# A mixture-of-experts tail with GpSimd splitting the gates and a first layer moved ahead, and a path walk with three jumps in place of four

**Trace summary.** The page is one execution under the profiler, slowest core; times in us unless marked ns, Lnnn a source line. Parts: engine busy times, 40 slices in busy tenths (PEclk is TensorE's granted clock), DMA queues, the critical chain, the costliest instruction groups (busy, mean ns, idle before and its releaser), DMA issues.

```text
span 109.7 us, 2203 instructions; the slowest of 8 cores (107.6 to 109.7 us)
## 1 busy us (share of the span) xinstructions
PE 81.2 (74%) x582; PEld 59.3 (54%) x582; DVE 93.4 (85%) x566; ACT 64.0 (58%) x124; POOL 41.6 (38%) x84
## 2 busy tenths in 40 slices
PE   3889933169129997949663999598998975999960
PEld 3778833069125664617552997483744543656730
DVE  5478761999999999999999888768599999987991
ACT  0747659497477355699992000218399995796500
POOL 7568619810006830003300695002007746043700
PEclk9999995556955799999999589959999999999997
DMA  2937933749100000000000000000000000000005
GB/s 60 260 63 202 273 51 45 66 97 293 48 6 0 0 0 3 0 0 6 0 4 6 2 0 6 0 0 0 6 0 0 0 3 0 0 0 0 0 6 191
DMA packets 9280, 4.66 MB, mean 42 GB/s; under 512 B 4154, under 2 KB 9220, under 8 KB 9268
## 3 DMA queue, kind: packets, MB, share of 16 engines
q1 hardware_dynamic: 7716, 3.53, 13.8%
q10 hardware_dynamic: 1392, 0.85, 2.7%
q0 software_dynamic: 160, 0.14, 0.9%
HBM read 3.70 MB, written 0.79 MB: 41 GB/s over the span
## 4 chain that ended last, share of the span: by engine, by line
DVE 50%; PE 34%; DMA 8%; issue 4%; ACT 1%; DVEq 1%
PE bank L984 10%; DVE arena L1171 10%; DVE arena L1184 8%; PE bank L1036 8%; DVE arena L1181 6%; DVE DF L1153 4%; DVE LF L1158 4%; DVE xt L1387 4%; DMA ct<-ctx 3%; PE bank L752 3%; DMA Dall<-lane_rows 3%; DVE junk L1253 3%; DMA lane_rows<-dist 2%; PE bank L784 2%; PE bank L930 2%
## 5 line engine op out<-in xcount | busy, mean ns | idle before, releaser
L1181 DVE TENSOR_TENSOR_SCAN arena<-arena,Dall 128x33 f32<-128x33 f32 x70 | 15.4, 219 | 3.0 <-DMA Dall<-lane_rows 3.0
L412 POOL TENSOR_TENSOR Dall<-turned,Dall 128x512 f16<-128x512 f32 x9 | 10.4, 1159 | 15.4 <-ACT turned L725 15.4
L1036 PE MATMUL bank<-w,Dall 128*128 128x256 f16 x108 | 14.0, 273 | 2.6 <-DVE xt L1387 2.1
L752 PE MATMUL bank<-ident,ones 128*128 128x128 f32 x68 | 11.9, 318 | 3.5 <-POOL ones L360 1.8
L1171 DVE TENSOR_TENSOR arena<-arena 128x32 f32<-128x32 f32 x70 | 13.9, 198 | 0.0
L879 PE MATMUL bank<-DF,gather 128*128 128x128 f16 x64 | 10.1, 231 | 4.8 <-DVE LF L1158 4.8
L1036 PEld LDWEIGHTS bank<-w,Dall 128*128 128x128 f16 x108 | 9.6, 97 | 6.9 <-DVE xt L1387 2.8
L1387 DVE SCALAR_TENSOR_TENSOR xt<-bank,gout,xt 128x256 f32<-128x256 f32 x32 | 13.0, 474 | 0.1
L984 PE MATMUL bank<-xT,w 128*128 128x512 f16 x54 | 12.7, 380 | 0.3 <-ACT xT L520 0.3
L752 PEld LDWEIGHTS bank<-ident,ones 128*128 128x128 f32 x68 | 10.5, 224 | 4.0 <-POOL ones L360 1.8
L879 PEld LDWEIGHTS bank<-DF,gather 128*128 128x128 f16 x64 | 6.7, 106 | 7.8 <-DVE DF L1153 5.4
(11 more groups left out here) (263 smaller groups left out, 204.9 us busy)
## 6 DMA issues: line engine op xcount, KB each, us to landing
w1f<-L_ffn_rW SPq DMA_DIRECT2D x2, 512.0 KB, 9.2
w2f<-L_ffn_rW SPq DMA_DIRECT2D x1, 1024.0 KB, 7.1
xt<-x SPq DMA_DIRECT2D x4, 128.0 KB, 4.2
ct<-ctx ACTq DMA_DIRECT2D x4, 128.0 KB, 4.4
out<-xt SPq DMA_DIRECT2D x2, 128.0 KB, 1.8
out<-xt ACTq DMA_DIRECT2D x2, 128.0 KB, 1.8
lane_rows<-dist SPq DMA_DIRECT2D x3, 64.0 KB, 3.0
w1f<-L_ffn_sW SPq DMA_DIRECT2D x1, 128.0 KB, 7.3
```

The costliest lines, as they stand in the source:

```text
L412: return nc.gpsimd.tensor_tensor(o, whole, high, ALU.subtract)
L752: nc.tensor.matmul(o, ones[:, :], ident[:, :], start=True, stop=True)
L1036: mm = nc.tensor.matmul(pY[s][k], halves[:, s % 3, a, S * k:S * k + S], w2[:, b, expert[s], :], start=(k % 2 == 0 and (a, b) == (0, 0)), s ...
L1181: nc.vector.tensor_tensor_scan(R[:, t + 1, :], M[:, t, :], Dall[:, t, :], BIG, ALU.min, ALU.add).then_inc(costs, 1)
```

**Old kernel.**

| | us |
|---|---|
| median of three runs | 110.86 |
| the profiled execution | 111.52 |
| span of its slowest core | 109.7 |
| spans of the eight cores | 107.6 to 109.7 |
| TensorE busy (582 instructions) | 81.2 |
| VectorE busy (566) | 93.4 |
| ScalarE busy (124) | 64.0 |
| GpSimd busy (84) | 41.6 |

**Task.**

```python
def _align_one(small, large):                      # 128 x 256 each, 32 batches
    D = _pairwise_euclidean(small, large)
    R = _dtw_cost(D)                               # the 128 x 128 table of costs
    i_idx, j_idx, valid = _backtrack(R, T_small, T_large)
    contrib = small[i_idx] * valid[:, None]
    return jnp.zeros((T_large, d)).at[j_idx].add(contrib)

x = x + jnp.tanh(g_xattn[0]) * vmap(_align_one)(ctx_1024, _layernorm(x))
X = _layernorm(x)
shared = silu(X @ sW1 + sb1) @ sW2 + sb2
activation = sqrt(softplus(X @ routing_W.T + expert_bias))
top_vals, top_idx = top_k(activation, 2)           # 2 of 8 experts
combine = sum(one_hot(top_idx, 8) * top_vals[..., None], axis=-2)
hdn = silu(einsum('nd,edh->enh', X, rW1) + rb1)
y = einsum('enh,ehd->end', hdn, rW2) + rb2
x = x + jnp.tanh(g_ffn[0]) * (shared + einsum('ne,end->nd', combine, y))
```

**Change tried.** The walk: `V` of the fourth jump is no longer formed. A group's first row takes its other end from the next group's last row: a fifth placing matrix, made ahead of the loop, puts it there. `VB` has four columns, five matmuls form `pSpan`, and the first mask's comparison reads PSUM.

The tail: GpSimd takes the root before its first low half; it forms the three parts of the gates after its third low half; VectorE forms the gates after three normalisations and makes two more ahead of the first gathering; TensorE issues a sixth first layer ahead of the second layers.

```diff
-        place_row = sb("place_row", [P, GROUP, P], F16)
+        place_row = sb("place_row", [P, GROUP + 1, P], F16)
...
-        VB = sb("VB", [P, GROUP + 1, B], F16)
+        VB = sb("VB", [P, GROUP, B], F16)
...
             low(jumps[:, 2:GROUP, 1:S], code[:, 2:GROUP, 1:S], code[:, 2:GROUP, 0:S - 1]).then_inc(jumps_r, 1)
-            jump(0)
...
-            low_halves(0)
             pool.wait_ge(sort_r, B)
             nc.gpsimd.tensor_tensor(root[:, :, :], sorted_sp[:, :, 0:2].rearrange("p k a -> p a k"), half[:, 0:2 * B].rearrange("p (a k) -> p a k", a=2),
                                     ALU.pow).then_inc(pw, 1)
-            for s in range(1, NE):
+            low_halves(0)
+            pool.wait_ge(rt, 2)
+            low_halves(1)
+            low_halves(2)
+            nc.gpsimd.tensor_copy(cfb[:, :, 2:5, :], gate[:, :, :].unsqueeze(2).to_broadcast([P, B, 3, E])).then_inc(parts_r, 1)
+            pool.wait_ge(parts_r, 1)
+            nc.gpsimd.tensor_tensor(res[:, :, :], gate[:, :, :], cfb[:, :, 2, :], ALU.subtract).then_inc(parts_r, 1)
+            pool.wait_ge(parts_r, 2)
+            nc.gpsimd.tensor_copy(cfb[:, :, 1:6:4, :], res[:, :, :].unsqueeze(2).to_broadcast([P, B, 2, E])).then_inc(parts_r, 1)
+            pool.wait_ge(parts_r, 3)
+            nc.gpsimd.tensor_tensor(res2[:, :, :], res[:, :, :], cfb[:, :, 1, :], ALU.subtract).then_inc(parts_r, 1)
+            pool.wait_ge(parts_r, 4)
+            nc.gpsimd.tensor_copy(cfb[:, :, 0, :], res2[:, :, :]).then_inc(parts_r, 1)
+            for s in range(3, NE):
                 low_halves(s)
...
             pe.wait_ge(vb_r, 1)
-            for r in range(GROUP):
-                mm = nc.tensor.matmul(pSpan, place_row[:, r, :], VB[:, r:r + 2, :], start=(r == 0), stop=(r == GROUP - 1))
-            mm.then_inc(span_ps, 1)
+            for r in range(1, GROUP):
+                nc.tensor.matmul(pSpan, place_row[:, r, :], VB[:, r - 1:r + 1, :], start=(r == 1), stop=False, skip_group_check=True)
+            nc.tensor.matmul(pSpan[:, B:2 * B], place_row[:, 0, :], VB[:, 0, :], start=False, stop=False, skip_group_check=True)
+
+            nc.tensor.matmul(pSpan[:, 0:B], place_row[:, GROUP, :], VB[:, GROUP - 1, :], start=False, stop=True,
+                             skip_group_check=True).then_inc(span_ps, 1)
             raise_clock(4, bank[5][:, 128:256])
...
             hidden(4)
+            hidden(HOLD)
             pe.wait_ge(w2l_r, 2)
...
                 if s == 2:
-                    pe.wait_ge(rt, 5)
+                    pe.wait_ge(parts_r, 5)
...
-                if s + HOLD < NE:
-                    hidden(s + HOLD)
+                if s + HOLD + 1 < NE:
+                    hidden(s + HOLD + 1)
...
+            nc.vector.tensor_copy(place_row[:, GROUP, :].rearrange("p (s g r) -> p s g r", s=2, r=GROUP)[:, :, 1:NG, 0],
+                                  owner[:, :, 0:NG - 1]).then_inc(sel_r, 1)
...
-            for r in range(GROUP - 1, -1, -1):
-                dve.wait_ge(jumps_r, 3 if r == 1 else 2 if r == 0 else 1)
+            for r in range(GROUP - 1, 0, -1):
+                dve.wait_ge(jumps_r, 2 if r == 1 else 1)
...
             dve.wait_ge(span_ps, 1)
+            dve.wait_ge(prep_c, 3)
+            nc.vector.tensor_scalar(below[:, 0, :], colpos[:, :], pSpan[:, 0:1], None, ALU.is_ge).then_inc(above_r, 1)
             nc.vector.tensor_copy(span[:, :, :].rearrange("p a b -> p (a b)"), pSpan).then_inc(span_r, 1)
-
-
-            dve.wait_ge(prep_c, 3)
+            dve.wait_ge(above_r, 1)
             dve.wait_ge(span_r, 1)
-            nc.vector.tensor_scalar(below[:, 0, :], colpos[:, :], span[:, 0, 0:1], None, ALU.is_ge).then_inc(above_r, 1)
-            dve.wait_ge(above_r, 1)
...
             normalised(2)
-            normalised(3)
-            normalised(4)
             dve.wait_ge(pw, 1)
...
-            gathered(0)
-            normalised(5)
-            nc.vector.tensor_copy(cfb[:, :, 2:5, :], gate[:, :, :].unsqueeze(2).to_broadcast([P, B, 3, E])).then_inc(rt, 1)
-            dve.wait_ge(rt, 3)
-            link(nc.vector.tensor_tensor(res[:, :, :], gate[:, :, :], cfb[:, :, 2, :], ALU.subtract))
-            nc.vector.tensor_copy(cfb[:, :, 1:6:4, :], res[:, :, :].unsqueeze(2).to_broadcast([P, B, 2, E])).then_inc(rt, 1)
-            dve.wait_ge(rt, 4)
-            link(nc.vector.tensor_tensor(res[:, :, :], res[:, :, :], cfb[:, :, 1, :], ALU.subtract))
-            nc.vector.tensor_copy(cfb[:, :, 0, :], res[:, :, :]).then_inc(rt, 1)
-            for s in range(1, NE):
+            normalised(3)
+            normalised(4)
+            for s in range(NE):
                 gathered(s)
                 if s + HOLD < NE:
                     normalised(s + HOLD)
```

More of the change, by code:

```diff
@@ L201, in build_kernel @@
         res = sb("res", [P, B, E])
+        res2 = sb("res2", [P, B, E])
         cf = sb("cf", [P, B, NB], BF16)
@@ L248, in build_kernel @@
             "lg_ps", "lg_r", "spa", "above_r", "chain", "sort_r", "pw", "rt", "cfT_ps", "cfT_r"))
-        h_ps, h_r, hs_r, hi2_r, hl_r, y_r, acc_r, o_out = (sem(n) for n in ("h_ps", "h_r", "hs_r", "hi2_r", "hl_r", "y_r", "acc_r", "o_out"))
+        parts_r, h_ps, h_r, hs_r, hi2_r, hl_r, y_r, acc_r, o_out = (sem(n) for n in ("parts_r", "h_ps", "h_r", "hs_r", "hi2_r", "hl_r", "y_r", "acc_r", "o_out"))
         block = ctx.enter_context(nc.Block())
@@ L347, in build_kernel @@
         READY = 7
-        SELECT = 6
+        SELECT = 7
         LANE = 14
@@ L1267, in _ @@
                                                op0=ALU.is_le, op1=ALU.mult, accum_out=V[:, r:r + 1]).then_inc(v_r, 1)
-            dve.wait_ge(v_r, GROUP + 1)
-            nc.vector.tensor_tensor(VB[:, :, :], V[:, :].unsqueeze(2).to_broadcast([P, GROUP + 1, B]),
-                                    batch[:, :].unsqueeze(1).to_broadcast([P, GROUP + 1, B]), ALU.mult).then_inc(vb_r, 1)
+            dve.wait_ge(v_r, GROUP)
+            nc.vector.tensor_tensor(VB[:, :, :], V[:, 1:GROUP + 1].unsqueeze(2).to_broadcast([P, GROUP, B]),
+                                    batch[:, :].unsqueeze(1).to_broadcast([P, GROUP, B]), ALU.mult).then_inc(vb_r, 1)
             dve.wait_ge(span_ps, 1)
+            dve.wait_ge(prep_c, 3)
+            nc.vector.tensor_scalar(below[:, 0, :], colpos[:, :], pSpan[:, 0:1], None, ALU.is_ge).then_inc(above_r, 1)
             nc.vector.tensor_copy(span[:, :, :].rearrange("p a b -> p (a b)"), pSpan).then_inc(span_r, 1)
-            dve.wait_ge(prep_c, 3)
+            dve.wait_ge(above_r, 1)
             dve.wait_ge(span_r, 1)
-            nc.vector.tensor_scalar(below[:, 0, :], colpos[:, :], span[:, 0, 0:1], None, ALU.is_ge).then_inc(above_r, 1)
-            dve.wait_ge(above_r, 1)
             nc.vector.scalar_tensor_tensor(out=mask[:, 0, :], in0=colpos[:, :], scalar=span[:, 1, 0:1],
```

**Forecast.** Bounds: the walk's last steps (67 to 72 us) and the tail from 82 us, at VectorE's pace. 110.86 - 0.45 (walk) - 1.8 (tail) = 108.6, with the clock 108.5 us; range 107.2 to 109.9.

**Outcome.** The kernel takes 106.97 us after the change (median of 10 runs, 106.47 to 107.51) against 110.94 us before (median of 10 runs beside them).

The account below looks back on a forecast made before the run.

Parts of the forecast that it names:

- a deduction for handing the split over: Tail: handing the gates' split to GpSimd would not be free, so only 1.8 us was taken as gain.
- a path thought hidden: Walk: the shorter path to the first mask was mostly hidden behind TensorE's four filler products, ending at 71.76 us.
- The jump: Walk: the fourth jump, 0.46 us on VectorE's chain, goes; 0.45 us gained, no more.
- The copy ahead of the loop: Ahead of the loop: the added copy falls into 3.0 us of VectorE waiting for a DMA and costs nothing.
- The root first and two normalisations moved behind the gates: Tail: root ends near 83.5 us, not 85.73, but first gathering stays at 87.4 to 87.9 against 87.6: no gain.
- The gathering stretch: Tail: 36 gatherings at about 0.41 us and four normalisations of 0.68, 17.6 us, ending at 105.2 against 107.5.
- The split as the whole cause: Tail: the gain is the gates' split, 1.9 us on VectorE between first and second gathering, moved to idle GpSimd.
- The sixth first layer: Tail: already done, it should keep TensorE ahead; as a danger, its 1.3 us push out the second layer.
- The clock: Before the span products: TensorE's shorter pause may keep its clock up in some cores, taking 108.6 to 108.5 us.
- The danger to the other side: Tail: GpSimd's five small operations delay the third low half and stall VectorE; with the sixth first layer, 111.2 us; slower 0.03.

**Why the prediction was wrong.**

The main cause of the gain is the tail's gathering stretch, in which VectorE adds the experts' outputs, weighted by their gates, to the result (36 gatherings): from the first gathering to the end of the last it takes 17.36 us in place of 19.91 us in every core, 2.55 of the 3.97 us. Three things shortened it: a sixth first layer issued ahead (1.07 us), the split of the gates taken off VectorE (0.61 us), and a collision with GpSimd that no longer happens (0.90 us). The forecast had the sign and the place. It credited the stretch to the split alone and missed the size: 2.4 us were forecast (0.45 for the walk, 1.8 for the tail, 0.1 for the clock), 3.97 measured. Of the 1.6 us missed, 0.5 is a deduction for handing the split over that was not due, 0.25 a stretch summed too long, 0.45 the gates formed earlier, 0.1 a path thought hidden, and about 0.3 the clock.

- **The jump (0.45 us forecast): right.** The end of the cost loop to `VB` is 0.46 us shorter. The shorter path from `VB` to the mask, which was counted as nothing since it would hide behind TensorE's filler products, gave 0.10 us. This reading of the lines was wrong: the fillers took 1.48 us there since that core's clock had just fallen (1.14 us at full clock), and even in that core the first mask product started at 71.56 us, before the 71.76 us at which they were said to end and 0.15 us behind the mask.
- **The copy ahead of the loop is free: right.** The cores enter the loop at 17.5 to 18.3 us after the change, 17.4 to 18.7 before, in each behind a wait for a DMA.
- **The root first and two normalisations moved behind the gates: no gain forecast (first gathering at 87.4 to 87.9 us against 87.6), 0.45 us measured** (9.51 to 9.06 us from the logits to the first gathering, all cores). That the root would end near 83.5 us was right: it ends 5.33 us after the logits' scaling starts, which is 83.4 there. The step that failed was the counting of moved work only. Before, the first product with the root took 0.67 us, as it ran into a GpSimd subtraction of 512 columns, and the first gathering began 0.34 us after the start of the gates' last operation; now the product takes 0.18 us, and a normalisation begins 0.16 us after that start. Against that, an operation ahead of them which meets an earlier subtraction takes 1.03 us where it took 0.80. With the root put back behind the low half (GpSimd's subtraction of 512 columns for one expert), VectorE waits 0.64 us for it, and the two stretches together take 0.29 us more.
- **The gathering stretch: 1.8 us forecast, 2.55 measured.** The forecast added it up without the split, 36 gatherings at 0.41 us and four normalisations at 0.68 us, to 17.6 us, 2.3 less than before, and took 0.5 off for handing the split over to GpSimd. The 0.5 is the step that failed: GpSimd does the five operations in 1.5 us of a stretch in which nobody waits for it. The other 0.25 us is that these are lengths and not distances: from start to start a gathering takes 0.39 us and a normalisation 0.60, which makes about 16.4 us (an estimate from these rows), and waits for TensorE fill most of what is left to 17.36.
- **The split as the whole cause: 1.9 us on VectorE by the forecast, 0.61 measured.** The 1.9 us block was 1.02 us of work and 0.89 us of a copy held by GpSimd's subtraction, and part of its work was covered by waits for TensorE. With the split alone put back into the changed kernel the stretch grows by 0.61 us and the kernel takes 107.87 us.
- **The sixth first layer: no term of its own, 1.07 us measured.** It was named as a condition ("TensorE should keep ahead"), on which the 17.6 us rested, and as a danger (1.3 us that push out the second layer). With five first layers ahead the kernel takes 108.22 us and the stretch 18.43 us, for VectorE then waits 1.4 us for TensorE in place of 0.6. It did start the second layer later against the logits (82.53 - 75.76 = 6.77 us in place of 84.22 - 78.10 = 6.12), but the first gathering is not held by that.
- **These add up.** 0.61 for the split, 1.07 for the first layer and, with both put back, 0.90 us left (19.01 against 19.91), which the timelines give to the collision that the new order avoids: 2.58 in sum against 2.55. Moving the split to GpSimd in the old order would have taken the copy out of the collision as well; no kernel with that alone was run, so the 0.90 us is not the order's alone.
- **The clock: 0.1 us forecast, about 0.5 measured.** The metric is the slowest core, and before the change three of eight cores took 6.05 to 6.54 us from the first mask product to the logits in place of 5.20, at a granted clock of 0.50. None of the 40 core records of the five kernels profiled with the new walk shows it. With TensorE's pause cut from 1.2 to 0.76 us by two more filler products, and nothing else, none of eight cores showed it, and the old kernel gained 0.52 us (ratio 0.9953, 0.9922 to 0.9983); the stretches leave 0.41 us of the 3.97 for it. The forecast saw the pause, but read the row of one core as the rule and not as an event that hits some of the cores.

The danger to the other side, that the split on GpSimd would delay its low halves and hold VectorE, didn't come: GpSimd's third low half ended at 86.53, the five operations followed until 88.01, and the fourth low half, 1.16 us from 88.01, was not waited for.

The Trainium skill's GPSIMD Engine Reference, Specifications, says that GpSimd shares its SBUF interfaces with VectorE, with contention for instructions that have two SBUF inputs or run in a two-port mode. By that rule, the trace agrees for an operation on two SBUF tiles (0.19 to 1.03 us), and for the gatherings, which have one input in PSUM and kept their 0.41 us beside a subtraction. The copy that was held (0.21 to 1.09 us) has one SBUF input, and no row shows whether it ran in a two-port mode. The trace does not agree for the operations beside the root, shown below; there the measurement decides.

**What to carry to other kernels.**

Before counting a block on the busiest engine at its full length, see what of it is work, what is another engine's hold on it, and what of it covers waits that come back once it's gone: here 1.91 us were 0.89 of hold and 1.02 of work, of which 0.61 counted. Where two engines wait for each other in turn, look for what relieves the second too: here each relief paid by itself, 0.61 and 1.07 us, and the two added up. And where the metric is the slowest of several cores, look at all cores for a stretch whose length differs: a pause that costs nothing itself was followed here by 0.85 to 1.34 us in three of eight.

**What the runs showed of the hardware.**

- A pause of TensorE of 1.2 us, behind 0.94 us of fillers, was followed by a fall of the clock to 0.50 for 3 to 4 us in three of eight cores of the same kernel; 0.69 to 0.76 us was not, in eight cores, nor 0.66 to 0.74 us in 40. The Trainium skill's TensorE: Matmul & The Clock Gate, What's actually happening, describes a gate between 1.2 and 2.4 GHz set by how busy TensorE has been recently; the two levels are those that the rows show.
- A VectorE operation on two SBUF tiles that met GpSimd's subtraction of 128x512 lasted until about its end: 1.03 us in place of 0.19, and a copy 1.09 in place of 0.21. Not all GpSimd work holds VectorE so. During the root, a power of 128x8 that ran from 79.43 to 81.09, VectorE's operations on two SBUF tiles kept their length, and the one that met the subtraction behind it did not:

```profile
79.85 0.18 DVE L1371 TENSOR_TENSOR oh<-sp,sorted_sp 128x32 f32<-128x32 f32 x1
79.95 0.18 DVE L1372 TENSOR_TENSOR eq<-sp,sorted_sp 128x32 f32<-128x32 f32 x1
80.17 0.19 DVE L1373 TENSOR_TENSOR eq<-eq,rank 128x32 f32<-128x32 f32 x1
```

- A small operation on GpSimd, 32 to 96 columns, took 0.22 to 0.27 us, close to VectorE's 0.19 to 0.21.
